# Two graph networks on one core: host-laid transposes, a combine carried over the loop, layer-norm work spread on VectorE

## What was changed

The host also hands in x transposed (by groups), adj transposed, and W_lin and network 1's weights transposed. So the transposes on TensorE of x in layer 0 of network 0, of adj in both networks and of all weights go; in network 0 layer 0 ScalarE and GpSimd split x from SBUF. Weights arrive and are split in thirds. In network 0 the combine of the step's last instance is carried into the next step (between N 2 and N 3, like the others), the scores come after two H projections in place of one, and the layer norm is spread between the splits of N. In network 1 the scaling and the residual are spread between bias additions.

```diff
     def plan():
         for k in range(INST):
+            pl, pg = divmod((k - 1) % INST, PAIR)
             order += [("N", l, g, i) for i in range(KC)]
-            order += [("C", pl, pg, t) for t in range(GT)] if k else []
+            order += [("C", pl, pg, t) for t in range(GT)]
             order += [("N", l, g, i) for i in range(KC, 2 * KC)]
             order += [("H", l, g, t) for t in range(GT - 1)]
...
+            order += [("T", nl, ng, c) for c in range(KC)] if nl else []
+            order += [("H", l, g, GT - 1)]
...
# TensorE, network 0
-            for m, (_, l, kind) in enumerate(mats):
-                if kind == LIN:
-                    pe.wait_ge(w_in[m], 16)
...
-                            last = pe.transpose(bank[l * KC + c][:, k * P:(k + 1) * P], stage[m][:, k, c * P:(c + 1) * P], ident[:, :])
...
                     project(it, l, g, 0)
+                    project(it, l, g, 1)
                     scores(it, l, g)
-                    project(it, l, g, 1)
                     project(it, l, g, 2)
-                    if k < INST - 1:
+                    if nl:
                         head(it, nl, ng)
-                        project(it, l, g, 3)
-                    else:
-                        project(it, l, g, 3)
-                        if last:
-                            next_weights(EARLY)
-                        else:
-                            head(it + 1, nl, ng)
-                        combine(it, l, g)
-                        if last:
-                            next_weights(LATE)
+                    project(it, l, g, 3, KC if last and k == INST - 1 else 0)
...
# ScalarE and GpSimd, network 0: x from SBUF
+            def split_x(it, g, c):
...
+                act.wait_ge(xt_in[c], (it * PAIR + g + 1) * 16)
+                act.activation(HT[g][0][:, c, :], F[:, c, :], ACT.Copy).then_inc(ht_hi, 1)
...
+            def split_x(it, g, c):
+                pool.wait_ge(ht_hi, (it * INST + g) * KC + (c + 1))
+                pool.tensor_tensor(HT[g][1][:, c, :], F[:, c, :], as_f32(HT[g][0][:, c, :]), ALU.subtract).then_inc(xt_lo, 1)
...
# VectorE, network 0
                     split_n(it, l, g, 0)
-                    if k == 0 and not first:
-                        ended = finish(it, it - 1, LAYERS - 1, 1)
-                    for i in range(1, KC):
-                        split_n(it, l, g, i)
-                    if k:
-                        statistics(it, *divmod(k - 1, PAIR))
-                    for i in range(KC, 2 * KC):
-                        split_n(it, l, g, i)
-                    if k:
-                        ended = finish(it, it, *divmod(k - 1, PAIR))
...
+                    split_n(it, l, g, 1)
+                    split_n(it, l, g, 2, GT if none_before else 0)
+                    if not none_before:
+                        statistics(it, *before)
+                    split_n(it, l, g, 3)
+                    if not none_before:
+                        factors(it, *before)
+                        ended.update(scale(*before[1:], range(0, 2)))
+                    split_n(it, l, g, 4)
+                    if not none_before:
+                        ended.update(scale(*before[1:], range(2, GT)))
+                    split_n(it, l, g, 5)
+                    if ended:
+                        residual(it, before[0], before[2], ended)
+                    add_bias(it, l, g, 0)
+                    add_bias(it, l, g, 1)
                     mask_scores(it, l, g)
...
# VectorE, network 1
                     add_bias(it, l, g, 0, (UPPER, LOWER))
-                    before, ended = it if k else it - 1, None
                     if k or not first:
-                        ended = finish(it, before, *divmod((k - 1) % INST, PAIR))
+                        ended.update(scale(it, before, pl, pg, range(0, 2)))
                     add_bias(it, l, g, 0, (SELF,))
-                    add_bias(it, l, g, 1)
+                    if k or not first:
+                        ended.update(scale(it, before, pl, pg, range(2, GT)))
+                    add_bias(it, l, g, 1, (UPPER,))
+                    if ended:
+                        residual(it, before, pg, range(0, 2), ended)
+                    add_bias(it, l, g, 1, (LOWER,))
+                    if ended:
+                        residual(it, before, pg, range(2, GT), ended)
+                    add_bias(it, l, g, 1, (SELF,))
...
# last step of network 0: TensorE ends with combine, VectorE with the whole layer norm and the last weights
+            minus_mean(STEPS - 1, 0)
+            statistics(STEPS, STEPS - 1, LAYERS - 1, 1)
+            factors(STEPS, STEPS - 1, LAYERS - 1, 1)
+            ended = scale(LAYERS - 1, 1, range(GT))
+            residual(STEPS, STEPS - 1, 1, ended)
             final_statistics(STEPS, STEPS - 1, 1, ended)
-            next_weight(LATE[2])
             minus_mean(STEPS - 1, 1)
-            next_weight(LATE[3])
+            for i in NEXT_MATS[PAIR]:
+                next_weight(i)
...
# the host
+    rows = np.asarray(inputs["x"]).reshape(GROUPS, GT * P, KC, P)
+    laid = {"x": np.asarray(inputs["x"]).reshape(GRAPHS * NODES, D),
+            "x_t": rows.transpose(0, 3, 2, 1),
+            "adj_t": np.asarray(inputs["adj"]).transpose(0, 2, 1)}
+    for name in TURNED:
+        laid[name] = np.asarray(inputs[name]).transpose(0, 2, 1)
```

More of the change, by code:

```diff
@@ L32, with __init__ @@
 class Plan:
-    def __init__(self, body, last, head, skip_at=0):
+    def __init__(self, body, last, head, skips):
         self.jobs, self.body, self.last = len(body), body, last
-        self.ahead = body.index(head[0])
+        self.ahead = body.index(head[0]) if head else len(body)
         self.behind = len(body) - self.ahead - len(head)
         assert body[self.ahead:self.ahead + len(head)] == head
[L45 to L48, removed]
+        assert len(skips) == -len(body) % RING
+        skips = [body.index(name) for name in skips]
+        self.bank_of = {name: (p + sum(p >= s for s in skips)) % RING for p, name in enumerate(body)}
         self.need = {}
@@ L120, in __init__, with network0, plan @@
         self.all_stored = (STEPS + 1) * 16
-def network0(nc, core, x, adj, w_left, w_right, w_lin, b_lin, ln_a, ln_b, out):
-    EARLY, LATE = range(0, 2), range(2, len(core.next_mats))
-    def plan(last):
+def network0(nc, core, x, x_t, adj, adj_t, w_left, w_right, w_lin_t, b_lin, ln_a, ln_b, out):
+    def plan():
         order = []
@@ L186, in network0 @@
         x_in, a_in, x_free, a_free = ([sem(f"{n}{g}") for g in range(PAIR)] for n in ("x_in", "a_in", "x_free", "a_free"))
+        xt_in, xt_lo = [sem(f"xt_in{c}") for c in range(KC)], sem("xt_lo")
         stored = core.stored
@@ L194, in network0 @@
         v_done = sem("v_done")
-        w_in = [sem(f"w_in{m}") for m in range(len(stage))]
-        c_in, w_hi, w_lo, w_t, zeroed, made = (sem(n) for n in ("c_in", "w_hi", "w_lo", "w_t", "zeroed", "made"))
-        MADE = 4
+        w_in = [[sem(f"w_in{m}{k}") for k in range(KC)] for m in range(len(stage))]
+        c_in, w_hi, w_lo, zeroed, made = (sem(n) for n in ("c_in", "w_hi", "w_lo", "zeroed", "made"))
+        MADE = 6
         xg = x.rearrange("(g t p) d -> g p t d", p=P, t=GT)
@@ L230, in store @@
                 sp.dma_start(og[step * PAIR + g], O[g][:, :, :]).then_inc(stored[g], 16)
-            for m in range(HEAD_MATS):
-                weight(m)
-            sp.wait_ge(made, MADE)
-            load(0, 0, first=True)
-            for m in range(HEAD_MATS, len(mats)):
-                weight(m)
+            for k in range(KC):
+                load_x_t(0, 0, k)
+                weight(0, k)
+            for m in range(1, HEAD_MATS):
+                for k in range(KC):
+                    weight(m, k)
+            sp.wait_ge(made, MADE)
+            blocks(A[0], ag[0], a_in[0])
+            blocks(AT[0], atg[0], a_in[0])
+            for c in range(KC):
+                sp.wait_ge(xt_lo, c + 1)
+                load_x_t(0, 1, c)
             for l in range(LAYERS):
@@ L240, in _ @@
                     sp.dma_start(dst[:, l], src[l].partition_broadcast(P)).then_inc(c_in, 16)
-            load(0, 1, first=True)
+            for m in range(HEAD_MATS, len(mats)):
+                for k in range(KC):
+                    weight(m, k)
+            blocks(A[1], ag[1], a_in[1])
+            blocks(AT[1], atg[1], a_in[1])
+            for g in range(PAIR):
+                load_x(0, g)
             for i in range(len(raw)):
-                sp.wait_ge(w_lo, i + 1)
+                sp.wait_ge(w_lo, (i + 1) * KC)
@@ L280, in head, with weight_ready, project_scores @@
             def head(it, l, g):
-                if l == 0:
-                    pe.wait_ge(a_in[g], (it + 1) * 32)
-                    ps = start(("A", l, g, 0), it - (g == 0))
+                pe.wait_ge(o_ready, it * PAIR + g + 1)
+                for c in range(KC):
+                    ps = start(("T", l, g, c), it)
```

(112 more changed lines are left out.)

315 lines of the change are left out of this document (142 added, 173 removed).

## The program it belongs to

```python
# network 0, layer l (adj_tri: strict upper part of adj)
m_left  = h @ W_left[l].T ;  m_right = h @ W_right[l].T
u = (h @ m_left.T)/temper * (adj_tri + diag) + (h @ m_right.T)/temper * adj_tri.T
e = exp(u) * adj ;  att = e / (sum(e, 2) + 1e-10)
h = relu(layer_norm(att @ (h @ W_lin[l].T + b_lin[l]), ln_a[l], ln_b[l]))   # eps 1e-3 on sigma, ddof 1
# network 1, layer l
a = softmax(h @ h.T / temper) * adj ;  att = a / (sum(a) + 1e-10)
ctx = (att*upper) @ hl + diag(att) * hs + (att*lower) @ hr     # hl, hs, hr: three projections of h
h = relu(layer_norm(ctx))
# whole
x = _layernorm(x + network0(x, adj)) ;  out = _layernorm(x + network1(x, adj))
```

## Baseline

| what | value |
|---|---|
| time, median of 3 | 1851.78 us (1851.05 to 1853.59) |
| profiled execution: its own time, span | 1853.36 us, 1851.6 us |
| busy: PE, PEld, DVE, ACT, POOL | 1762.2, 1663.7, 1423.8, 641.0, 785.9 us |
| PE busy in network 1's loop, 1120 to 1800 us | 668.5 of 680 us; DVE 608.5 us |
| PE busy / DVE busy, 330 to 800 us (network 0) | 453.2 / 316.7 of 470 us |
| mean granted clock, 330 to 800 us | 0.98; 0.83 in 480 to 490 us, where PE is busy 6.8 us |
| PE, last 52 us | busy 28.2 us; none after 1830 us |
| N matmuls (L307) | 1728 in 404.9 us |
| H matmuls (L328) | 1152 in 217.3 us |
| score matmuls (L320) | 1152 in 154.9 us |
| combine matmuls of network 0 (L339) | 384 in 79.0 us |
| DVE split of N (L647) | 689 ns each |
| DVE normalisation of network 0, scale (L702), centre (L690), statistics (L675) | 616, 613, 553 ns each |
| DVE scale of network 1 (L1317) | 974 ns each |

### Its profile

The page is one execution under the profiler, slowest core; times in us unless marked ns, Lnnn a source line. Parts: engine busy times, 40 slices in busy tenths (PEclk is TensorE's granted clock), DMA queues, the critical chain, the costliest instruction groups (busy, mean ns, idle before and its releaser), DMA issues. The chain is left out here.

```text
span 1851.6 us, 32106 instructions
## 1 busy us (share of the span) xinstructions
PE 1762.2 (95%) x10312; PEld 1663.7 (90%) x10312; DVE 1423.8 (77%) x3275; ACT 641.0 (35%) x1406; POOL 785.9 (42%) x866
## 2 busy tenths in 40 slices
PE   7999999999999999999879999999999999999994
PEld 6889989899798988989779999999999999999994
DVE  4676666757657676676758988989889898888987
ACT  3233233333332333333433343333333243342432
POOL 2244243243332442343334554545555455454543
PEclk9999999999999999999989999999999999999997
DMA  5011020100101001010130110202112021110200
GB/s 196 1 38 37 11 63 1 54 20 17 57 0 54 20 17 57 0 55 18 63 120 1 52 57 17 91 0 69 40 34 74 0 68 40 52 57 17 69 1 34
DMA packets 66320, 77.52 MB, mean 42 GB/s; under 512 B 19120, under 2 KB 66224, under 8 KB 66224
## 3 DMA queue, kind: packets, MB, share of 16 engines
q1 hardware_dynamic: 66224, 76.56, 13.0%
HBM read 51.38 MB, written 25.17 MB: 41 GB/s over the span
## 5 line engine op out<-in xcount | busy, mean ns | idle before, releaser
L998 PE MATMUL core_bank<-core_w,n_ht 128*128 128x384 f32 x3456 | 626.4, 337 | 14.2 <-DVE n_hs L1263 14.2
L998 PEld LDWEIGHTS core_bank<-core_w,n_ht 128*128 128x128 f32 x3456 | 597.8, 188 | 19.3 <-DVE n_hs L1263 19.3
L307 PE MATMUL core_bank<-n_ht,core_w 128*128 128x512 f32 x1728 | 404.9, 392 | 0.7 <-DVE n_ht L640 0.7
L307 PEld LDWEIGHTS core_bank<-n_ht,core_w 128*128 128x128 f32 x1728 | 324.6, 189 | 67.0 <-DVE n_ht L640 1.1
L1148 POOL TENSOR_TENSOR n_hl<-n_hb,n_hl 128x384 fp32r<-128x384 f32 x256 | 251.6, 1004 | 167.8 <-ACT n_hl L1076 165.5
L1076 ACT ACTIVATE n_hl<-n_hb 128x384 fp32r<-128x384 f32 x256 | 126.8, 523 | 438.9 <-DVE n_hb L1263 438.9
L647 DVE TENSOR_TENSOR n_n<-core_bank,n_n 128x512 fp32r<-128x512 f32 x192 | 128.1, 689 | 150.8 <-ACT n_n L413 133.3
L530 POOL TENSOR_TENSOR n_hl<-n_hb,n_hl 128x384 fp32r<-128x384 f32 x128 | 120.3, 941 | 246.8 <-ACT n_hl L429 218.6
L328 PE MATMUL core_bank<-core_w,n_ht 128*128 128x384 f32 x1152 | 217.3, 337 | 0.0
L413 ACT ACTIVATE n_n<-core_bank 128x512 fp32r<-128x512 f32 x192 | 112.9, 595 | 262.4 <-PE core_bank L307 262.4
L328 PEld LDWEIGHTS core_bank<-core_w,n_ht 128*128 128x128 f32 x1152 | 199.5, 188 | 2.5
(11 more groups left out here) (129 smaller groups left out, 2294.3 us busy)
## 6 DMA issues: line engine op xcount, KB each, us to landing
core_x<-in_x SPq DMA_DIRECT2D x16, 768.0 KB, 4.6
x<-core_o SPq DMA_DIRECT2D x16, 768.0 KB, 3.8
core_x<-x SPq DMA_DIRECT2D x16, 768.0 KB, 4.5
out<-core_o SPq DMA_DIRECT2D x16, 768.0 KB, 4.0
n_xt<-x SPq DMA_DIRECT2D x15, 768.0 KB, 4.8
core_a<-in_adj SPq DMA_DIRECT2D x64, 64.0 KB, 3.6
n_raw<-in_L_gnn_W_lin SPq DMA_DIRECT2D x2, 576.0 KB, 7.1
n_raw<-in_L_gnn_Wl SPq DMA_DIRECT2D x2, 576.0 KB, 10.0
```

Of the source, the lines that this page charges most:

```text
L307: last = pe.matmul(ps[:, :], lhsT=W[l][side][a][:, k, c * P:(c + 1) * P], rhs=HT[g][b][:, k, :], start=(k == 0 and j == 0), stop=(k == KC ...
L998: last = pe.matmul(ps[:, 0:D], lhsT=HT[g][:, a, c, t * P:(t + 1) * P], rhs=W[l][m][b][:, c, :], start=(c == 0 and j == 0), stop=(c == KC - ...
```

## Timing with the edit

The kernel now needs 4.5% less time.

| | before | after |
|---|---|---|
| median | 1852.68 us (1851.05 to 1853.91) | 1769.08 us (1768.34 to 1770.5) |
| ratio | | 0.9552, 95% interval 0.954 to 0.9564 |
| profiled execution, its span | 1851.6 us | 1768.8 us |
| busy PE, DVE, POOL | 1762.2, 1423.8, 785.9 us | 1702.6, 1372.2, 857.5 us |

83.6 us less, as predicted in sum (1768). Part by part the prediction was right in only some of its terms. The first view is that of rows 2 for the kernel after: TensorE's waits over the span.

What follows compares the result with a forecast made beforehand. TensorE was taken as the bound: 52 (transposes) + 10 (scores' stalls) + 9 (network 1's spread) + 10 (start) - 4 (boundary) = 77, some 7 us more from the clock: 84 us less, 1768 us, range 1745 to 1792.

Steps and rivals of the forecast that it cites:

- TensorE bounds the kernel, removed work counts in full: 52.2 us of transposes: Whole kernel: TensorE busy 1762 of 1852 us; transposes of x, adj and network 1's weights leave its stream, 52.2 us less.
- 10 us of the scores' stalls and 7 us of the clock: Scores at loop starts waited 15.7 us for VectorE: 10 us won; fewer stalls keep full clock, some 7 us more.
- They don't vanish: the last split of N ends 0.3 to 0.7 us after two projections: Scores' waits remain: in many instances VectorE's last split of N ends some 0.3 to 0.7 us after two projections.
- 9 us from spreading network 1's normalisation, beside 10.1 us of adj transposes: Network 1: row projections waited 14.2 us behind the normalisation burst; spreading wins 9 us, removed adj transposes 10.1 us.
- 10 us sooner at the start: First 20 us: without W_lin's transposes and the wait for whole matrices, the first projection starts about 10 us sooner.
- At the boundary 8 us of transposes less, 4 given back: Between the networks: removed weight transposes, 8.2 us, had partly filled a VectorE tail that stays, so 4 us given back.
- the tail as it was: End of the kernel: the 23 us tail was expected unchanged.

## Afterwards

### Why the time fell by 83 us, and which parts of the prediction held

The main cause of the measured outcome is that network 0's loop boundary no longer stops TensorE: about 39 of the 83 us lie at its seven boundaries and in the instance behind each. Second come the 24 us of transposes that left network 0's loop, third the 11 us of network 1, where VectorE was relieved. With the combine of a step's last instance (and its statistics) put back at the step's end alone, the span rose from 1768.8 to 1806.9 us. With all transposes of x and adj put back on TensorE alone it rose to 1793.8. With VectorE's 16 copies put back in network 1 it was 1776.6, with network 1's normalisation in one burst 1773.8, with network 0's old order inside an instance 1775.7. These are single undoings of the kernel after, and don't add up: in network 1 the copies, the burst and the transposes together are 14.9 us where 11.2 were won. VectorE was relieved in network 0 as well (16 copies of adj gone, 48 splits of x moved to GpSimd, 0.68 us each). No run puts these back, and before, 0.87 us of each boundary's waits ended with such a split; what part they have in the 39 us is not shown. They do not close the boundary by themselves: with the combine not carried they were still gone, and a boundary took 31.7 us or more at five of seven.

- **"TensorE bounds the kernel, removed work counts in full: 52.2 us of transposes."** The direction held, the term was too large. It took the busy time of a group, 24.3 us for the 192 transposes of x. A group's busy time runs to the end of its last matmul, while the next group has already started: 12 transposes are 1.47 us busy, and the next group starts 1.22 us after them. With the 320 transposes of x and adj put back the span rose by 25.0 us, where the prediction had 44.0 for them: 24.2 in network 0's loop, for 14 groups of graphs (1.91 us busy and 1.73 us of time each), next to nothing for the first two groups, which stood in waits for other engines, and 0.5 in network 1, where 64 of them are 10.1 us busy and TensorE had waited for VectorE anyway. By my estimate from these rows some 8 of the 19 us too many are overlap (in the kernel before the 16 of a group are listed with 1.47 + 0.60 us), and 11 are transposes that stood where they cost nothing, in waits as far as was followed. The Trainium skill, Perfetto Trace Analysis, section Identifying the Most-Contended Engine, says that the busy share of matmuls is not a good measure of how close TensorE is to its roofline, since its instructions are pipelined. These rows agree that busy time misleads, 1.91 us of it against 1.73 us of time.

- **"10 us of the scores' stalls and 7 us of the clock."** Far too small. Between the first and last scores network 0 lost 66.0 us; less 24.2 for the transposes, about 42 us are gaps and clock. Some 39 of them lie at the seven boundaries (each with the instance behind it): about 7 us at each of the five with a stall of the scores, 2 at the other two. The step that failed was to price the boundary by the one row with 15.7 us. Beside the 3.17 us stall a boundary held two waits of the combine (0.21 and 0.87 us), the combine broken in pieces, and a second price behind the stall: scores of 6.05 us in place of 4.58, with the granted clock 0.65 from 483 to 487 us, that is in part at 1.2 GHz. The Trainium skill, TensorE: Matmul & The Clock Gate, section HAM oscillation, describes idle gaps that return in a loop and a cold start behind each; the trace of before agrees, with 1.47 us lost behind 3.17 us of idle time. With the combine not carried it was less regular: the slow stretch came behind five of seven boundaries with like gaps.

- **"They don't vanish: the last split of N ends 0.3 to 0.7 us after two projections."** Wrong. All scores together waited 0.3 us: around 523 us the last split of N ended at 522.9 us, 0.7 us before the two projections did. VectorE's durations were added as if they stood end to end. Five splits of 689 ns each span 3.08 us, 0.6 us apart, and from the start of the third split to the end of the sixth the kernel after takes 10.0 us, where the listed durations of that work add up to 11.5. Nor was the second projection needed against a stall: with the scores behind one projection and the scaling behind the six splits, the combine still carried, no scores waited and the span was 6.9 us longer.

- **The carried combine was not named as a term.** The prediction had it only inside the 10 us of the scores' stalls; undone alone it costs the most, 46.1 us in network 0. At a step's end there is, without x's transposes, nothing between the last projection and a combine that needs that projection's result through VectorE, ScalarE and GpSimd; TensorE stood for 1.58 and 2.06 us and then, at five of seven boundaries, ran its 54 matmuls at a lower clock, in 13.94 us in place of 12.47 in one that was looked at. Inside the next instance three banks of projections cover that chain. Taking only the normalisation out of the loop start in the kernel before gave 6 us (1847.93): the stall went, and waits for x from memory (5.9 us) and for a bank (7.2 us) came. What part of the 42 us a carried combine alone would win in the kernel before, with x's transposes still there, was not tried.

- **"9 us from spreading network 1's normalisation, beside 10.1 us of adj transposes."** 19 us forecast, 11.2 measured. The limit at the heads of the 16 layer-0 instances is VectorE: the copy of the transposed adj, which the prediction did not price, costs 7.7 us when put back, the spread 6.7 in that stretch, the transposes 0.5; they overlap. Some of the spread's gain is shorter instructions: the 128 scalings take 861 ns in the mean after and 974 before, with a median of 614 and 615 and longest ones of 1377 and 1379, so fewer of them are long; with the normalisation back in one burst they take 975 again. The Trainium skill, SBUF — State Buffer, section Who interferes with whom, says that a VectorE instruction with two SBUF inputs contends with a GpSimd one that reads SBUF; both read SBUF here, and the durations are in keeping with it, but no run shows it by itself.

- **"10 us sooner at the start."** The first projection did start 12.9 us sooner (6.1 in place of 19.0 us), but the first scores only 1.8 us sooner. That is no firm number: kernels that are alike up to there had them at 31.3 to 33.6 us after, at 35.1 and 36.1 before. VectorE starts on N only when all bias and gain rows have landed, at 19.7 us, and TensorE waited for it, 4.5 us, and then ran at a granted clock of 0.66 from 21 to 30 us. The carried order has its part: where the combine stood at the step's end, the first instance's six projections took six free banks, and the first scores came at 26.1 in place of 33.3 us. The carrying pays some 7 us for its 46.

- **"At the boundary 8 us of transposes less, 4 given back"; the tail as it was.** Held: 3.0 us less, with a wait of 22.1 us for VectorE's last normalisation and weight splits; the last 45 us are 0.7 us shorter.

So the sum was right by luck: terms that were together some 27 us too large (network 0's transposes by 10, network 1 by 8, the start by 8, the stretch between the networks by 1) met one about 25 us too small (gaps and clock of network 0, 17 forecast and 42 measured).

### What to carry to other kernels

Price a piece of TensorE's work by the distance between the starts of its neighbours, not by its group's busy time, and ask at every place whether TensorE or a wait sets the pace there: the same kind of transposes cost 108 ns each in one network's loop and 8 ns each (0.5 us for 64) in the other. In a software-pipelined loop look at the boundary first; where all instances but the last have a piece delayed by one, try to carry the last one's over the boundary as well (undone alone, this cost 38.1 us of the span), and the time between the same instruction of neighbouring instances (31.80 against 26.5 us) shows in one line what is to be had. Removing filler work may open a gap that it hid, and then the order has to change with it: the combine at the step's end waited 0.21 and 0.87 us with x's transposes in front of it and 1.58 and 2.06 us without them, though other parts of the order had changed too, so the share of the transposes is not shown.

### What the runs showed of the hardware

- Two short idle times close together can cost clock, but don't always: behind 1.58 and 2.06 us, with 9 matmuls between them, the granted clock over the next 5 us was 0.66 to 0.76 at five boundaries, in part at 1.2 GHz, and 1.00 at the two others (one of the five has 1.54 and 2.22 us). 54 matmuls took 13.94 us in one of the five and 12.42 in one of the two.
- A 128x128 fp32 transpose is listed with 272 to 282 ns and moves TensorE's stream on by 108 ns, in rows of 16.
- VectorE instructions in a row start closer than their length: 128x512 ones of 0.69 us stood 0.6 us apart.
